# Four max steps of the fourth layer moved in front of the score that waits for ScalarE

**Trace summary.** How to read it: one execution, slowest core, us unless ns; L and a number is a source line. 1 busy time by engine, 2 the same in 40 slices (tenths; PEclk the granted TensorE clock), 3 DMA queues, 4 the chain that set the end, 5 groups by cost and what they waited for, 6 DMA issues and landing times. The chain is left out here.

```text
span 2814.9 us, 45698 instructions
## 1 busy us (share of the span) xinstructions
PE 2441.0 (87%) x15607; PEld 1478.6 (53%) x15730; DVE 1536.2 (55%) x4364; ACT 1338.5 (48%) x2453; POOL 564.1 (20%) x591
## 2 busy tenths in 40 slices
PE   5788888899994899999996898988988888888887
PEld 2344444599992566666895344444443433444443
DVE  4467766411112565555532566666667766677763
ACT  3344444555444333333133355555554666666665
POOL 2433333000005545552001111111101000111100
PEclk9799999999996899999997699999998999999999
DMA  4122222287782000000363211111122011111111
GB/s 142 51 69 76 77 78 66 92 231 224 227 223 79 24 21 25 25 26 5 104 193 105 67 40 51 55 52 53 50 79 60 22 49 52 52 52 40 36 35 31
DMA packets 132374, 214.08 MB, mean 76 GB/s; under 512 B 22664, under 2 KB 91824, under 8 KB 125232
## 3 DMA queue, kind: packets, MB, share of 16 engines
q1 hardware_dynamic: 119936, 188.72, 22.6%
q0 software_dynamic: 10240, 20.99, 2.4%
q10 hardware_dynamic: 1968, 1.44, 0.2%
HBM read 158.50 MB, written 51.40 MB: 75 GB/s over the span
## 5 line engine op out<-in xcount | busy, mean ns | idle before, releaser
L555 DVE TENSOR_REDUCE arena<-bank 128x1 f32<-128x512 f32 (+4 forms) x1216 | 725.9, 616 | 488.7 <-PE bank L544 259.1
L630 ACT ACTIVATE arena<-bank 128x512 f32<-128x512 f32 x640 | 375.3, 599 | 440.9 <-PE bank L620 368.7
L538 PE MATMUL bank<-arena 125*128 125x512 bf16 (+3 forms) x1536 | 481.4, 350 | 25.7 <-DVE arena L555 13.8
L608 PE MATMUL bank<-arena 128*128 128x512 bf16 (+3 forms) x1413 | 412.7, 337 | 98.8 <-ACT arena L630 44.4
L630 ACT ACTIVATE arena<-bank,inverse_scale 128x512 f32<-128x512 f32 x512 | 338.1, 688 | 219.2 <-PE bank L608 82.7
L608 PEld LDWEIGHTS bank<-arena 128*128 128x128 bf16 x1536 | 140.5, 101 | 416.4 <-ACT arena L630 226.4
L645 PE MATMUL bank<-arena 128*32 128x512 f32 (+3 forms) x3072 | 340.7, 527 | 0.9 <-ACT arena L630 0.8
L959 POOL DMA_INDIRECT back_rows<-sorted_out,back_now x160 | 154.7, 967 | 521.5 <-PE bank L620 237.4
L538 PEld LDWEIGHTS bank<-arena 125*128 125x128 bf16 x1536 | 148.6, 103 | 198.6 <-DVE arena L555 97.3
L1059 PE MATMUL bank<-arena 128*128 128x128 f32 x1664 | 202.5, 275 | 0.2 <-ACT arena L1230 0.2
L1230 ACT ACTIVATE arena<-bank,arena 128x256 f32<-128x256 f32 x320 | 131.9, 471 | 147.1 <-PE bank L1280 147.1
(11 more groups left out here) (250 smaller groups left out, 3561.4 us busy)
## 6 DMA issues: line engine op xcount, KB each, us to landing
arena<-k_parts SPq DMA_DIRECT2D x48, 576.0 KB
arena<-q_parts SPq DMA_DIRECT2D x48, 576.0 KB
arena<-in_L_ffn_w SPq DMA_DIRECT2D x80, 320.0 KB, 3.6
arena<-in_L_ffn_w SPq DMA_DIRECT2D x80, 258.0 KB, 2.8
arena<-sorted_in SPq DMA_DIRECT2D x104, 128.0 KB, 2.8
sorted_out<-arena SPq DMA_DIRECT2D x104, 128.0 KB, 3.6
arena<-in_L_ffn_w SPq DMA_DIRECT2D x24, 512.0 KB, 3.8
k_parts<-arena SPq DMA_DIRECT2D x24, 384.0 KB
```

The source lines that it names most:

```text
L538: ins = pe.matmul(mx[:, k * w:(k + 1) * w], Qx[0:KMAX, h, q * P:(q + 1) * P], Kx[0:KMAX, h, 0:w], start=(k == 0 or not L.causal), stop=not ...
L555: ins = dve.reduce_max(L.mx[:, g % 2, q, heads[0]:heads[-1] + 1], mx[:, 0:w * len(heads) - far].rearrange("p (j k) -> p j k", k=w - far), ...
L608: ins = pe.matmul(st[:, c:c + w], Kx[:, h, kb * P:(kb + 1) * P], Qx[:, h, T - w:T], start=(c == 0), stop=not (L.causal or far), skip_group ...
L630: act.activation(L.probs[:, n % L.PR, 0:w], st[:, 0:w], ACT.Exp, scale=L.scale).then_inc(L.st_free.sem, 1)
```

**Starting point.**

- median of 3 runs: 2751.01 us (2737.57 to 2751.68)
- span of the profiled execution: 2814.9 us
- PE busy: 2441.0 us (87%), 15607 instructions
- PEld busy: 1478.6 us (53%)
- DVE busy: 1536.2 us (55%)
- ACT busy: 1338.5 us (48%)
- POOL busy: 564.1 us (20%)
- mean granted TensorE clock: 0.928

**Task.**

```python
x = x + L3_attn(xn) + L3_ffn(xn)            # xn = layernorm(x)
# L3_attn: softmax(q k^T * scale + bias(distance)) v, then the output projection
# L3_ffn, with the two experts idx of the batch:
h = jnp.einsum('bsd,bkde->bkse', x, W1g) + b1g[:, :, None, :]
h = jax.nn.gelu(h, approximate=False)
o = jnp.einsum('bkse,bkef->bksf', h, W2g) + b2g[:, :, None, :]
return jnp.sum(o, axis=1) / k
```

**Patch.** In the fourth layer a function is laid over the position of each max step: the four max steps whose positions are 44.3, 45.3, 46.3 and 47.3 of a batch are given positions 43.30 and a little more, in their old order. So they stand behind the max step of 43.3 and in front of score 44, on TensorE and on VectorE alike, and scores 44 to 47 follow with no max step between them. Every other layer keeps its order. No instruction is added or removed.

```diff
@@ constants
+GELU_STEP, GELU_MAXES = 41, 4
@@ attention_plan
+            L.early_max = lambda at: at
@@ lay_out
-                        steps.append((begin - ahead + 0.3, "max", g, i, b))
+                        steps.append((L.early_max(begin - ahead + 0.3), "max", g, i, b))
@@ layer3
-                    (40.2, "hidden", 0), (40.3, "hidden", 1), (41.2, "gelu", 0), (41.3, "gelu", 1),
+                    (40.2, "hidden", 0), (40.3, "hidden", 1), (GELU_STEP + 0.2, "gelu", 0), (GELU_STEP + 0.3, "gelu", 1),
+            def early_max(at):
+
+                first = NG * L.slots * math.floor(at / (NG * L.slots)) + GELU_STEP + 2
+                late = at - first - 0.5
+                return first + 0.3 + 0.01 * late if 0 < late < GELU_MAXES else at
+            L.early_max = early_max
```

More of the change, by code:

```diff
@@ L1 @@
+import math
 from contextlib import ExitStack
```

**After the run.** Faster: a run takes 0.53% less time than it did.

The changed kernel takes 0.9947 of the time of before (95% interval 0.9933 to 0.9962): medians 2729.05 us against 2746.94 us, nine runs each.

The account below looks back on a forecast made before the run. TensorE was taken to set the pace in the fourth layer, with one stall per batch where the change acts. Order 4.5 us plus clock 5 us gave about 9 us, 2751 to 2742 us, range 2729 to 2756.

Parts of the forecast that it names:

- The stall is where the change acts, and the four max steps fit into it: Fourth layer, before score 44: TensorE waits 1.87 us for exponentials; max steps 44 to 47 fit, the last starting about 2210.1.
- A max step is worth the distance to the next start, 0.22 us, and not its record of 0.38 us: Each moved max step frees 0.22 us of TensorE where it stood; four make 0.88 us a batch.
- The order gains 4.5 us in all: Moving max steps in seven batches saves at most 6.2 us; scores 46 to 48 leaning on ScalarE take back a quarter.
- A filled stall avoids half of six dips, 5 us: Behind the stall at score 44, filling it avoids the clock's dip in about half of six batches: 5 us more.
- The price of 1.6 us a dip: In batches whose clock dips, scores 44 to 48 take some 1.6 us longer, estimated from their starts.
- the sum of 9 us: Whole kernel: the order's 4.5 us and the clock's 5 us make about 9 us, 2751 to 2742.
- A gain of over 0.5%: Whole kernel: faster by over 0.5%, chance 0.25; within 0.5% had 0.70 and slower 0.05.
- The way to the other side, the maxes holding the score back: Fourth max waits for VectorE beyond the stall, delays score 44 each batch, dips fall worse: 2758 us; slower had chance 0.05.

**Why the prediction came out right, and which of its terms was mis-sized.**

The main cause of the 14.6 us is TensorE's clock, with about 10 us; the shorter order of steps makes the other 4.6 us by the trace. In the profiles the clock fell to half at 11 places of the fourth layer (one of them double) between the first and the eighth Gelu step, and at 3 with the change; the granted clock of that stretch rose from 0.96 to 0.99, and the stretch shrank from 566.5 to 550.2 us. With nothing moved and only repeated matmuls put into the same stall, the kernel took 0.9964 (0.9949 to 0.9979) of before, 9.9 us less; with the same matmuls put where TensorE has no stall, 1.0014 (1.0002 to 1.0026). The page "TensorE: Matmul & The Clock Gate" of the Trainium skill (Part 1) says that the clock is gated by how busy the array has been; the runs here agree, since work of no use put into the stall raised the clock from 0.96 to 0.99.

The profiled stretch can be taken apart at two marks of each batch: score 32 (the score step at position 32 of the batch's 64), which waits for a DMA with its row maxima, and the issue of that DMA. A "dip" is one fall of the clock.

| part of the batch | before | after | saved in the stretch |
|---|---|---|---|
| Gelu start to the DMA's issue, no dip | 60.07 us | 59.41 to 59.42 us | order: 7 x 0.66 = 4.6 us |
| the same, with a dip behind the Gelu stall | 61.65 to 61.70 us | none | clock: 5 x 1.6 = 8.0 us |
| issue to score 32 | 6.35 to 7.06 us | 6.54 to 7.30 us | -1.6 us over six batches |
| score 32 to the next Gelu start | 13.97 to 14.98 us, all with a dip | 12.75 us, or 13.94 to 14.23 us with a dip | clock: 5.3 us |

That adds up to the 16.3 us. (The seventh batch has no wait at score 32; there the whole batch is 2.28 us shorter, one order gain and one dip.) So the clock is 13.3 us in the profiles. The timed runs say somewhat less: 9.9 us for the filled stall alone, and 14.6 - 4.6 = 10 us for the change. The granted clock of the timed executions fits. Its mean is 0.938 and 0.937 for the kernel before (25 and 17 executions), 0.942 with the change (9; the kernel before has no clocks on record beside these nine, so the other two sessions stand for it), 0.942 with the stall filled by repeated matmuls (8), and 0.939 with the same matmuls elsewhere (12). A rise of 0.004 over 2740 us is some 11 us, an estimate from these clocks.

**The stall is where the change acts, and the four max steps fit into it: right.** The forecast had the fourth of them held by VectorE's 0.76 us a pass and three banks, to start some 0.2 us ahead of the score. It started 2.98 us behind the start of the Gelu passes and the score at 3.32 us, as before.

**A max step is worth the distance to the next start, 0.22 us, and not its record of 0.38 us: right.** Four repeated 512-column matmuls put into the stall cut its idle piece from 1.87 to 1.01 us, 0.215 us each. The page "TensorE: Matmul & The Clock Gate" of the Trainium skill (Part 1, "Wait — 56ns, not 53.3ns?") gives 215.7 ns from start to start for 512 columns at full clock; this trace agrees.

**The order gains 4.5 us in all: right.** The forecast took 6.2 us and a quarter off, because the scores without maxes between them would lean on ScalarE. By the attend step behind score 49 the order had gained 0.66 us a batch, and that much was still there at the DMA's issue: 4.6 us over seven batches. In the profiles 1.6 us of it do not show, because the time from the issue to score 32 was 0.27 us longer on average. Whether the change does that is not shown: with the old order and the stall filled the same time was 6.11 to 6.84 us, so it moves by more than this between batches and kernels.

**A filled stall avoids half of six dips, 5 us: right in kind and too small by half. This is the term that was mis-sized.** The price of 1.6 us a dip was right. The count was not: the forecast looked only behind the Gelu stall, and took half of six. The change took away all five of the dips there, and also three of the six behind the DMA wait of score 32, and a double one there became single. The forecast had not looked at that wait, although it was the larger of the two, 2.5 to 3.2 us in the trace of the kernel before. The clock was worth about 10 us by the timed runs and 13.3 in the profiles, not 5, so that the sum of 9 us fell short of the measured 14.6.

**The time in its range is in part luck.** The median of 2729.05 us lies 0.05 us inside the lower bound of 2729. The forecast started from 2751.01 us, the median of three executions, and nine executions of the same kernel have 2746.94; the ratio applied to the first number gives 2736. A gain of over 0.5% had been given a chance of 0.25, and the measured gain is 0.53% (0.38 to 0.67%).

**The way to the other side, the maxes holding the score back: did not happen.** The score starts at the same distance.

What stays open is why the clock fell behind one wait and not behind an equal one. With the DMA wait of each batch filled by repeated matmuls and the Gelu stall left at its 1.87 us (0.9954 of before, 0.9937 to 0.9971), it fell behind the Gelu stall in three batches of seven; with the repeated matmuls at a place without a stall, in all seven, but behind the DMA wait in only one of six. The length of one wait alone doesn't decide it. When a wait comes may matter beside its length: in the kernel before, the 5 us from 5 us behind the Gelu start had a mean clock of 0.72, 0.73, 0.79 and 0.85 in the second to fifth batch, so the dip does not begin at a fixed distance from the stall. No run here tests that. The count of dips comes from one profiled execution of each kernel; the timed ratios and granted clocks bear out the size of the effects, not each count.

**What to carry to other kernels.**

When one engine's stall of 2 to 3 us comes back in every pass of a loop, look at the granted clock in the stretches behind it before costing the change: here work put into the stall gave 4.6 us by the time it saved elsewhere and about 10 by the clock. A cheap test is to put repeated, discarded matmuls into the stall, and the same number outside it. Look for every wait of that kind in the period, the long ones first. To tell a local gain from noise, follow it to a fixed mark such as the issue of the next DMA, and count the time from the issue to the step that waits for it apart.

**What the runs showed of the hardware.**

- The clock fell to half behind waits of only 1.4 to 3.4 us between stretches in which TensorE was busy throughout. With 1.44 us idle it fell in four of seven batches, and with the idle time 1.01 us, or broken into 0.43 and 0.29 us, in none of seven.
- A dip behind the Gelu stall cost 1.6 us (61.65 to 61.70 us to the next mark, against 60.07 without), and one behind score 32 1.2 to 1.5 us (13.94 to 14.23 us to the next Gelu start in the changed kernel, against 12.75).
- The DMA that score 32 waits for took 6.35 to 7.30 us from its issue to that score in the two kernels, though it is the same DMA in every batch.
- A stall costs more than its idle time. The Gelu stall idles TensorE for 1.87 us before score 44; repeated matmuls that left 1.01 us of it idle, and did no work that was needed, made the kernel 9.9 us faster by the ratio.
